# Stacking a head's three parts with one transfer instead of three, in an attention and feed-forward block

## The edit

The rows of a head are no longer stacked as three blocks of 16 but interleaved: row 3d+s holds part s of element d. `kT` and `qT` become one tile each, with three slots side by side on the free axis (keys: high, low, high; queries: high, high, low). The second high copy is made by a new VectorE step, `high_again` (`h` in the order). The source of a stack transfer is then 16 partitions with all three slots, its target 48 consecutive partitions, so `stack_heads` issues two transfers for a group and chunk instead of six, after copy and low part are both there; the waits for them count 2 instead of 6. The wide weights and the sign columns of group 0 are laid out in the interleaved order. The third slots take more SBUF, and the scratch for dynamic DMA is set to 1024. The list `ORDER` is another one.

```diff
-    nc = bass.Bass("TRN2", target_bir_lowering=False)
+    nc = bass.Bass("TRN2", target_bir_lowering=False, dynamic_dma_scratch_size=1024)
...
-        kT = [sb(f"kT_{n}", [P, NC, 2, CH], F32R) for n in ("hi", "lo")]
-        qT = [sb(f"qT_{n}", [P, NC, 2, QCH], F32R) for n in ("hi", "lo")]
+        kT = sb("kT", [P, NC, 3, 2, CH], F32R)
+        qT = sb("qT", [P, NC, 3, 2, QCH], F32R)
...
-                raw, to, into, slots, width = ((qT, Qs, q_in, ((0, 1), (2,)), QCH), (kT, Ks, k_in, ((0, 2), (1,)), CH))[what]
-                for h in range(2):
-                    sp.wait_ge((proj_hi, proj_lo)[h], projected(what, c, 1))
-                    for slot in slots[h]:
-                        for half in range(2):
-                            row = 64 * half + 2 + DH * slot
-                            sp.dma_start(to[row:row + DH, 2 * g:2 * g + 2, width * c:width * (c + 1)].bitcast(F32),
-                                         raw[h][64 * half + g:64 * half + 64:NG, c].bitcast(F32)).then_inc(into[c][g], 16)
+                raw, to, into, width = ((qT, Qs, q_in, QCH), (kT, Ks, k_in, CH))[what]
+                sp.wait_ge(proj_dup, PROJECTIONS.index((what, c)) + 1)
+                sp.wait_ge(proj_lo, projected(what, c, 1))
+                for half in range(2):
+                    row = 64 * half + 2
+                    sp.dma_start(to[row:row + 3 * DH, 2 * g:2 * g + 2, width * c:width * (c + 1)].bitcast(F32),
+                                 raw[64 * half + g:64 * half + 64:NG, c].bitcast(F32)).then_inc(into[c][g], 16)
...
-                        pe.wait_ge(k_in[half_q][g], 16 * 6)
-                        pe.wait_ge(q_in[half_q][g], 16 * 6)
+                        pe.wait_ge(k_in[half_q][g], 16 * 2)
+                        pe.wait_ge(q_in[half_q][g], 16 * 2)
...
-                copy(wide[0][:, what].rearrange("p k a (f c) -> p (k a f) c", f=2)[:, :, 2:ROWS].rearrange("p b (r d) -> p b r d", r=3),
-                     w_raw[:, what].rearrange("p k (b d g) -> p (k b) d g", b=4, g=NG)[:, :, :, 0].rearrange("p b (r d) -> p b r d", r=1)
-                     .to_broadcast([P, 4 * KC, 3, DH])).then_inc(i_whi, 1)
+                copy(wide[0][:, what].rearrange("p k a (f c) -> p (k a f) c", f=2)[:, :, 2:ROWS].rearrange("p b (d r) -> p b d r", r=3),
+                     w_raw[:, what].rearrange("p k (b d g) -> p (k b) d g", b=4, g=NG)[:, :, :, 0].rearrange("p b (d r) -> p b d r", r=1)
+                     .to_broadcast([P, 4 * KC, DH, 3])).then_inc(i_whi, 1)
...
+            def high_again(what, c):
+                raw, slot = ((qT, 1), (kT, 2))[what]
+                dve.wait_ge(proj_hi, projected(what, c, 1))
+                nc.vector.tensor_copy(raw[:, c, slot], raw[:, c, 0].bitcast(F32)).then_inc(proj_dup, 1)
```

More of the change, by code:

```diff
@@ L56 @@
 ORDER = """
[L57 to L68, removed]
+e0 f3 s0 e1 s1 n0 n1 w1 B0 q0 B1 q1 e2 f0 w0 s2 i1 J1-0 h1-0 f1 n2 i0 w2 J0-0 h0-0 s3 I1 n3 f2 C0 I0 K0 K1 P0 P1 M0-0 C1
@@ new lines @@
+M0-1 M0-2 B2 B3 q2 M1-0 K2 q3 K3 K4 J1-1 X0 P2 P3 M1-1 S0 M1-2 S1 C2 M2-0 h1-1 J0-1 S2 X1 K5 V0 V1 h0-1 S3 M2-1 S4 V2 M2-2
+C3 S5 M3-0 S6 K6 V3 K7 M3-1 X2 M3-2 Tw13-0 V4 K8 K9 S7 O0 S8 S9 V5 M4-0 Tw13-1 Tw13-2 V6 M4-1 X3 K10 Tw13-3 M4-2 S10 M4-3 V7
+S11 M4-4 V8 K11 K12 S12 M4-5 M4-6 V9 C4 S13 O1 K13 V10 V11 S14 M5-0 M5-1 V12 Tw13-4 K14 X4 M5-2 O2 K15 S15 K16 K17 S16 K18
+V13 S17 K19 M5-3 V14 V15 M5-4 K20 Tw13-5 S18 M5-5 V16 Tw13-6 S19 M5-6 A0 S20 M6-0 K21 Two-0 V17 V18 C5 S21 M6-1 O3 S22 M6-2
+S23 K22 M6-3 Tw13-7 V19 V20 M6-4 M6-5 A1 H0 X5 H1 M6-6 W0 R0-0 S24 Tfly-0 C6 M7-0 K23 V21 V22 S25 K24 Tfly-3 M7-1 R0-1 K25
@@ new lines @@
+S26 V23 Tfly-2 Tfly-1 Z0-0 M7-2 Tfly-4 K26 K27 K28 R0-2 K29 S27 K30 X6 K31 V24 V25 S28 K32 M7-3 S29 V26 R0-3 V27 R0-4 Tfly-5
+S30 K33 S31 M7-4 K34 V28 K35 S32 M7-5 V29 S33 O4 V30 R0-5 V31 S34 M7-6 S35 V32 Tfly-6 V33 Z0-1 S36 S37 C7 Tfly-7 K36 V34 V35
+R0-6 K37 S38 X7 K38 O5 L0 K39 K40 V36 S39 S40 Tfly-8 V37 K41 V38 S41 K42 S42 V39 U0-0 A2 Tfly-9 S43 S44 K43 V40 V41 S45 K44
+S46 V42 K45 V43 S47 O6 V44 V45 V46 K46 K47 Tfly-10 V47 U0-1 Tfly-11 Tw2-0 G0-0 G0-1 O7 U0-2 Tw2-1 U0-3 Tw2-2 A3 U0-4 R1-0
@@ L69 @@
+G0-2 Tw2-3 W1 R1-1 G0-3 R1-2 U0-5 U0-6 Z1-0 G0-4 R1-3 R1-4 G0-5 R1-5 G0-6 Z1-1 U0-7 D0-0 E0-0 G0-7 D0-1 E0-1 R1-6 L1 Y0-0 Q0
+F0-0 F0-1 U1-0 U1-1 G1-0 U1-2 U1-3 G1-1 U1-4 U1-5 G1-2 G1-3 U1-6 U1-7 D1-0 Y0-1 G1-4 D1-1 G1-5 E1-0 E1-1 F1-0 G1-6 G1-7 Y1-0
+F1-1 Q1 Y1-1
 """
@@ L172, in build @@
         w2 = [xT[h][:].rearrange("p k t -> p (k t)").rearrange("p (c d) -> p c d", c=NF) for h in range(2)]
-        aT = [qT[h][:].rearrange("p c m t -> p (c m t)").rearrange("p (k t) -> p k t", k=KC) for h in range(2)]
-        hT = [kT[h][:].rearrange("p c m t -> p (c m t)").rearrange("p (j t) -> p j t", j=NF) for h in range(2)]
+        aT = [qT[:].rearrange("p c s m t -> p (c s m t)")[:, KC * SQ * h:KC * SQ * (h + 1)].rearrange("p (k t) -> p k t", k=KC) for h in range(2)]
+        hT = [kT[:].rearrange("p c s m t -> p (c s m t)")[:, NF * HQ * h:NF * HQ * (h + 1)].rearrange("p (j t) -> p j t", j=NF) for h in range(2)]
         nT = [wqkv[0][:].rearrange("p m k n -> p (m k n)")[:, KC * HQ * h:KC * HQ * (h + 1)].rearrange("p (k t) -> p k t", k=KC) for h in range(2)]
@@ L197, in build @@
         l_st, l_mv, l_ve, l_rs, l_xn, l_T, l_hi, l_lo = (sem(f"l_{n}") for n in ("st", "mv", "ve", "rs", "xn", "T", "hi", "lo"))
-        proj, proj_hi, proj_lo, v_full, v_out = sem("proj"), sem("proj_hi"), sem("proj_lo"), sem("v_full"), sem("v_out")
+        proj, proj_hi, proj_lo, proj_dup, v_full, v_out = (sem(n) for n in ("proj", "proj_hi", "proj_lo", "proj_dup", "v_full", "v_out"))
         k_in = [[sem(f"k_in{n}_{g}") for g in range(NG)] for n in range(NC)]
@@ L408, in maxima @@
                     elif half_q == 0 or g == 0:
-                        pe.wait_ge(k_in[half_q][g], 16 * 6)
-                        pe.wait_ge(q_in[half_q][g], 16 * 6)
-                    else:
-                        pe.wait_ge(k_in[1][g], 16 * 6)
-                        pe.wait_ge(q_in[1][g], 16 * 6)
+                        pe.wait_ge(k_in[half_q][g], 16 * 2)
+                        pe.wait_ge(q_in[half_q][g], 16 * 2)
+                    else:
+                        pe.wait_ge(k_in[1][g], 16 * 2)
+                        pe.wait_ge(q_in[1][g], 16 * 2)
                 wait_for_banks(("M", u, k))
@@ L601, in output_hi @@
                     for g in range(1, NG):
-                        act.wait_ge(q_in[0][g], 16 * 6)
+                        act.wait_ge(q_in[0][g], 16 * 2)
                     for g in range(NG):
-                        act.wait_ge(q_in[1][g], 16 * 6)
+                        act.wait_ge(q_in[1][g], 16 * 2)
                 act.wait_ge(a_T, n + 1)
@@ L614, in hidden_hi @@
                     for g in range(1, NG):
-                        act.wait_ge(k_in[0][g], 16 * 6)
+                        act.wait_ge(k_in[0][g], 16 * 2)
                     for g in range(NG):
-                        act.wait_ge(k_in[1][g], 16 * 6)
+                        act.wait_ge(k_in[1][g], 16 * 2)
                 elif j == 0:
@@ L683, in keys_or_queries_hi @@
                         act.wait_ge(proj, projected(what, c, m))
-                        copy(kT[0][:, c, m], banks[:, m, :]).then_inc(proj_hi, 1)
+                        copy(kT[:, c, 0, m], banks[:, m, :]).then_inc(proj_hi, 1)
                 else:
                     act.wait_ge(proj, projected(what, c, 1))
-                    copy(qT[0][:, c], banks[:, :, 0:QCH]).then_inc(proj_hi, 2)
+                    copy(qT[:, c, 0], banks[:, :, 0:QCH]).then_inc(proj_hi, 2)
             def fill(part):
@@ L771, in keys_or_queries_lo @@
                         dve.wait_ge(proj_hi, projected(what, c, m))
-                        minus_hi(kT[1][:, c, m], banks[:, m, :], kT[0][:, c, m]).then_inc(proj_lo, 1)
+                        minus_hi(kT[:, c, 1, m], banks[:, m, :], kT[:, c, 0, m]).then_inc(proj_lo, 1)
                 else:
                     dve.wait_ge(proj_hi, projected(what, c, 1))
-                    minus_hi(qT[1][:, c], banks[:, :, 0:QCH], qT[0][:, c]).then_inc(proj_lo, 2)
+                    minus_hi(qT[:, c, 2], banks[:, :, 0:QCH], qT[:, c, 0]).then_inc(proj_lo, 2)
+            def high_again(what, c):
+                raw, slot = ((qT, 1), (kT, 2))[what]
+                dve.wait_ge(proj_hi, projected(what, c, 1))
+                nc.vector.tensor_copy(raw[:, c, slot], raw[:, c, 0].bitcast(F32)).then_inc(proj_dup, 1)
             def reduce_maxima(u, k):
@@ L895, in _ @@
             last.then_inc(wide_zero, 1)
-            step = {"s": first_stats, "n": first_norm, "B": x_lo, "q": queries_x_lo, "I": direct_stacked, "J": keys_or_queries_lo,
+            step = {"s": first_stats, "n": first_norm, "B": x_lo, "q": queries_x_lo, "I": direct_stacked, "J": keys_or_queries_lo, "h": high_again,
                     "M": reduce_maxima, "C": join_maxima, "P": keep_values, "O": normalise,
@@ L917, in wide_lo @@
```

(8 more changed lines are left out.)

## The computation

```python
def attention(x, Wq, Wk, Wv, Wo, bo):
    q, k, v = ((x @ W.T).reshape(B, S, 16, 16).transpose(0, 2, 1, 3) for W in (Wq, Wk, Wv))
    scores = einsum('bhqd,bhkd->bhqk', q, k) / sqrt(16)
    attn = softmax(where(causal, scores, -inf))
    return einsum('bhqk,bhkd->bhqd', attn, v).transpose(0, 2, 1, 3).reshape(B, S, D) @ Wo.T + bo

def ffn(x, W1, W2, W3):
    hidden = silu(x @ W1.T) * (x @ W3.T)
    return fwht(hidden) @ W2.T          # fwht: Walsh-Hadamard over the 1024, times 1/32

x = x + layernorm(attention(layernorm(x)))
x = x + layernorm(ffn(layernorm(x)))
```

## The kernel as it stood

| | |
|---|---|
| measured time, median of 3 (range) | 171.37 us (169.43 to 171.74) |
| profiled execution, own time | 169.99 us |
| its span, slowest core | 168.5 us |
| TensorE busy | 142.8 us (85%) |
| VectorE busy | 106.6 us (63%) |
| ScalarE busy | 93.6 us (56%) |
| GpSimd busy | 84.0 us (50%) |
| mean granted TensorE clock, slowest core | 0.931 |
| transfers issued by SyncE: `Ks` from `kT` | 28 from high and 14 from low, 64 KB each, 2.4 us from issue to landing |
| the same: `Qs` from `qT` | 28 from high and 14 from low, 32 KB each, 2.0 and 1.9 us |
| W2, 1024 KB | 11.5 us from issue to landing |

### Its profile

How to read it: one execution, slowest core, us unless ns; L and a number is a source line. 1 busy time by engine, 2 the same in 40 slices (tenths; PEclk the granted TensorE clock), 3 DMA queues, 4 the chain that set the end, 5 groups by cost and what they waited for, 6 DMA issues and landing times.

```text
span 168.5 us, 4294 instructions; the slowest of 8 cores (159.2 to 168.5 us)
## 1 busy us (share of the span) xinstructions
PE 142.8 (85%) x1344; PEld 107.5 (64%) x1344; DVE 106.6 (63%) x203; ACT 93.6 (56%) x158; POOL 84.0 (50%) x151
## 2 busy tenths in 40 slices
PE   5766996989890999999916999999999998999970
PEld 2345885766650655565505775666779997899960
DVE  6856959845660577989980089884304689667533
ACT  5994743464744605698700668898976531344400
POOL 6489740003240580465630086897998475125611
PEclk9999999999997555999985899999999999999996
DMA  3740212121589222224990000000000000000101
GB/s 110 200 127 31 73 43 95 47 82 64 112 302 258 89 71 81 71 71 85 99 314 7 0 4 0 4 0 6 0 4 2 4 2 0 0 4 0 62 4 62
DMA packets 9349, 10.90 MB, mean 65 GB/s; under 512 B 1776, under 2 KB 7472, under 8 KB 9328
## 3 DMA queue, kind: packets, MB, share of 16 engines
q1 hardware_dynamic: 9328, 10.63, 22.6%
HBM read 5.97 MB, written 0.52 MB: 39 GB/s over the span
## 4 chain that ended last, share of the span: by engine, by line
PE 38%; SPq 35%; issue 9%; DMA 7%; DVE 4%; ACT 3%; POOL 1%; DVEq 1%; POOLq 0%; ACTq 0%
SPq L280 32%; PE ps L325 15%; DMA stage<-w2T 7%; PE ps L466 6%; PE ps L448 5%; PE ps L532 4%; PE ps L543 3%; ACT Ks L561 2%; PE ps L420 1%; PE ps L435 1%; POOL wqkv_lo L910 1%; DVE mp L787 1%; DVE hid L866 1%; PE ps L508 1%; PE ps L479 1%
## 5 line engine op out<-in xcount | busy, mean ns | idle before, releaser
L787 DVE TENSOR_REDUCE mp<-ps 128x2 f32<-128x1024 f32 x32 | 38.3, 1221 | 22.6 <-PE ps L426 20.1
L568 ACT ACTIVATE Pt<-ps 128x1024 f32<-128x1024 f32 (+3 forms) x48 | 37.7, 815 | 13.0 <-PE ps L448 12.8
L991 POOL TENSOR_SCALAR_AFFINE_SELECT Pt<-Pt 128x256 f32<-128x256 f32 x32 | 12.9, 415 | 28.3 <-ACT Pt L568 28.0
L420 PE MATMUL ps<-Ks,Qs 64*128 64x512 f32 (+1 forms) x96 | 22.8, 479 | 4.7 <-ACT Pt L568 4.2
L448 PE MATMUL ps<-Qs,Ks 64*128 64x256 f32 (+3 forms) x192 | 21.9, 315 | 1.0 <-DVE mp L787 0.7
L466 PE MATMUL ps<-Pt,Vg 128*32 128x256 f32 (+3 forms) x384 | 22.5, 347 | 0.0
L325 PE MATMUL ps<-wqkv_hi,w_hi 128*128 128x256 f32 x128 | 22.1, 286 | 0.1
L448 PEld LDWEIGHTS ps<-Qs,Ks 64*128 64x128 f32 x192 | 15.6, 196 | 10.0 <-issue 8.7
L325 PEld LDWEIGHTS ps<-wqkv_hi,w_hi 128*128 128x128 f32 x128 | 18.1, 191 | 0.4 <-issue 0.2
L910 POOL TENSOR_TENSOR kT_lo<-hid,kT_hi 128x256 fp32r<-128x256 f32 x16 | 11.8, 743 | 12.6 <-ACT kT_hi L561 12.5
L420 PEld LDWEIGHTS ps<-Ks,Qs 64*128 64x128 f32 x96 | 10.8, 209 | 9.4 <-issue 8.6
(11 more groups left out here) (131 smaller groups left out, 286.5 us busy)
## 6 DMA issues: line engine op xcount, KB each, us to landing
Ks<-kT_hi SPq DMA_DIRECT2D x28, 64.0 KB, 2.4
stage<-x SPq DMA_DIRECT2D x4, 256.0 KB, 5.3
stage<-w1T SPq DMA_DIRECT2D x1, 1024.0 KB, 7.7
stage<-w3T SPq DMA_DIRECT2D x1, 1024.0 KB, 10.8
stage<-w2T SPq DMA_DIRECT2D x1, 1024.0 KB, 11.5
Ks<-kT_lo SPq DMA_DIRECT2D x14, 64.0 KB, 2.4
Qs<-qT_hi SPq DMA_DIRECT2D x28, 32.0 KB, 2.0
xq_s<-xq SPq DMA_DIRECT2D x1, 512.0 KB, 9.2
```

The lines of the kernel that those rows point to most:

```text
L420: mm = nc.tensor.matmul(banks[:, half, at:at + w], Qs[rows, 2 * g + pp, i * P:(i + 1) * P], Ks[rows, 2 * g + pp, k0:k0 + w], start=True, s ...
L568: nc.scalar.activation(Pt[:, t % PBUF, :, 0:w].rearrange("p (a f) q -> p f a q", f=2), ring(("S", t))[:, :, 0:2 * w].rearrange("p f (a q) ...
L787: nc.vector.tensor_reduce(mp[:, 2 * pair:2 * pair + 2, slot], banks, AX.X, ALU.max, negate=True).then_inc(m_red, 1)
L991: nc.gpsimd.affine_select(out=diagonal, in_=diagonal, compare_op=ALU.is_ge, fill=0.0, base=1, pattern=[[0, HG], [2, P // 2]], channel_mult ...
```

## Timing with the edit

Change in run time: -4.8%.

The change made the kernel faster: 163.97 us (162.17 to 165.63, four runs) against 171.5 us (169.43 to 171.74), ratio 0.952, 95% interval 0.938 to 0.966. The profiled execution took 162.17 us, its slowest core 160.6 us (168.5 before). The ratios leave out executions in which one die was slowed against the other, so they differ a little from the ratio of the medians.

A forecast was written before the change was run, and what follows sets the result against it. The prediction took SyncE's transfer queue, which makes TensorE wait, to bound the kernel. Waits of 9 us plus 8 us of lower clock, less 7 us lost to VectorE and short waits, left 10 us: 161 us, between 156.5 and 167.5.

The forecast's parts named there:

- 0.6 us for an issue: SyncE's transfer queue: issues are served one after another, each taking about 0.6 us, for 32 KB as for 64 KB.
- 17 us for the 28: Stack transfers on SyncE's queue: one transfer for three leaves 28 issues, about 17 us, where 84 needed some 52 us.
- both waits: TensorE at the second half's first unit (3.97 us) and at the Hadamard step (4.96 us): both go, 9 us.
- the first gap: Start of the second half: TensorE's 3.97 us without work, with stack data still to land, was to go.
- the lower clock behind it: TensorE from 50 to 70 us, granted clock 0.66: its 15.45 us of work would take about 5.2 us less.
- the forecast of 10 us: Whole kernel: of 17 us from waits and lower clock, 10 us were to remain as gain, giving 161 us.
- the deduction of 7 us: VectorE, busy 16.94 of 20 us in the second stretch: row maxima become the limit; 7 us lost there and to short waits.
- The copies: Four added copies on VectorE: at 0.69 us for a 128x512 subtraction, they cost at most 4 us.
- The sum: Whole kernel: 9 us of waits plus 8 us from full clock make 17 us, of which 7 us are lost.

## Afterwards

### Why the prediction was right, and which step missed

It said 161 us, between 156.5 and 167.5, for a kernel of 171.4 us; measured were 163.97 us, 4.8% less than before.

**The main cause: 84 stack transfers stood in one queue ahead of what TensorE needed, the load of w2T above all.** Transfers are issued one after another by one engine, mostly 0.6 us each whatever their size, and the load of w2T (the weights W2 for the Hadamard step) came last, at 78.15 us of a 168.5 us span. It landed as TensorE had stood still for 4.96 us. Earlier the second chunk's stack, in the same queue, had let it stand still for 3.97 us. From the Hadamard step to the end the work is a fixed length: 76.7 to 76.9 us on every core after the change. With 28 transfers w2T went out at 61.91 us, the step started 6.1 us earlier (83.85 against 89.93 us on the slowest cores) and ran at full clock (1.96 us for eight matmuls against 3.75 us). Cutting the new kernel's transfers in three again, with everything else kept, gave 173.65 us; the fewer transfers with the old list of units gave 160.79 us; the new list without them 172.05 us (the kernel before took 170.01 us beside them). So the fewer transfers made the whole gain. The forecast said 0.6 us for an issue, 17 us for the 28 and that both waits go; the 28 took 20 us, and both waits went.

The Trainium skill (DMA: Bandwidth & Descriptors, "Rules for kernel authors") advises to coalesce many small transfers, "under 64 KB you're paying mostly overhead". This case agrees and goes beyond: at 64 KB as at 192 KB an issue took 0.6 us, and the larger one landed only 0.8 us later.

**The step that missed: the first gap and the lower clock behind it were priced too high.** The forecast counted 9 us of waiting in two gaps (4.0 and 5.0 us) and 8 us of lower clock (5.2 us from 50 to 70 us, 1.0 and 2.0 us in the two stretches of 20 us behind), 17 us, and then took 7 us off for VectorE and new short waits. The kernel with 28 transfers and the old list runs the same units in the same order as the kernel before, so each term can be measured. Here is the stretch from the first unit of the second half to TensorE's arrival at the Hadamard step, on the slowest core before and on the slowest one with 28 transfers (PE, PEld, DVE, ACT, POOL, granted clock, DMA):

```profile
54.53:84.97 30.44, 29.39 (x298) 17.37 (x298) 24.87 (x28) 18.99 (x30) 16.66 (x28) 0.80 0.38 87
...
53.45:80.37 26.92, 25.15 (x298) 14.83 (x298) 24.84 (x28) 18.75 (x30) 16.66 (x28) 1.00 0.38 93
```

The stretch starts only 1.1 us earlier, not 4.0. TensorE no longer waits 3.97 us there, but it comes there 2.4 us later: it has waited 1.40 us for VectorE ahead of the first maxima, and this core lost some clock behind that wait (0.90 over 20 to 30 us, 1.00 before). The stretch itself is 3.5 us shorter, where the lower clock was priced at 6.2 us: the forecast let TensorE's busy time shrink by as much as the clock was short, but the same 298 matmuls took 29.39 us at 0.80 and 25.15 us at full clock, 14% less and not 20%. Then 4.6 us of the wait for w2T go, and 2.2 us behind the step. Together that is 11.4 us of the slowest core's span (168.5 to 157.1) instead of 17, and 9.2 us of the measured time (170.01 to 160.79). That the forecast of 10 us came out near this is partly luck: the deduction of 7 us, meant for another place, happened to cover the 5.8 us by which the terms were too high.

**What neither gap alone is worth.** The start of the Hadamard step is the later of two things, the landing of w2T and TensorE's own progress. The trace of the kernel before has a core on which the first gap is missing: core 4 waited 0.61 and 0.31 us around 50 us, kept the full clock until 70 us, reached the Hadamard step at 81.42 us, 3.6 us before the slowest core did, and then waited 7.43 us for w2T. Its span was 168.1 us, against 168.5 us on the core with the first gap. Its busy time by stretch (PE, PEld, DVE, ACT, POOL, granted clock, DMA):

```profile
50.00:60.00 10.00, 7.90 (x98) 4.64 (x90) 8.44 (x8) 6.26 (x11) 6.29 (x12) 1.00 0.26 82
60.00:70.00 10.00, 9.58 (x119) 6.02 (x120) 8.98 (x15) 7.68 (x13) 4.78 (x10) 1.00 0.22 72
```

And its timeline at the Hadamard step:

```profile
88.85 3.75 PE L543 MATMUL ps<-stage,had_s 128*128 128x256 f32 x8 [7.43 <-DMA stage<-w2T]
```

Loading w2T earlier in the kernel before, with the first gap left in, gave 166.31 us and showed the second limit behind the first: TensorE no longer waited for the load, but on the slowest core came to the step only at 88.8 us, after the first gap and 34.0 us at a mean clock of 0.68. So the load alone was worth 3.7 us, and both together 9.2 us. That the first gap alone would be worth next to nothing is read from core 4; no run took away that gap alone.

**The deduction had the wrong place.** VectorE was to be the next limit between 70 and 90 us. In the stretch above it is busy 24.84 of 26.92 us and TensorE 25.15, at full clock, and TensorE stands still for 1.8 us in all: both are nearly full, and neither holds the other up for long. VectorE cost time earlier, ahead of the first maxima. The copies were priced at 4 us at most and took 3.9 us in all on the changed kernel's slowest core, but unevenly. The first copy of the keys took 2.22 us and the second 0.69 us, for the same shape. Here are both in the timeline of VectorE (start, duration):

```profile
15.19 2.22 DVE L780 CAST kT<-kT 128x1024 fp32r<-128x1024 f32 x1
...
43.91 0.69 DVE L780 CAST kT<-kT 128x1024 fp32r<-128x1024 f32 x1
```

And the timeline of GpSimd around the first and the second:

```profile
14.97 1.00 POOL L915 TENSOR_TENSOR w_lo<-Pt,w_hi 128x384 fp32r<-128x384 f32 x1
15.91 0.96 POOL L946 MEMSET Ks<- 128x1024 f32 x1
16.82 1.43 POOL L915 TENSOR_TENSOR w_lo<-Pt,w_hi 128x384 fp32r<-128x384 f32 x1
...
43.96 0.84 POOL L915 TENSOR_TENSOR mcat<-mp,mcat 128x4 fp32r<-128x4 f32 x2
```

The long copy lies beside GpSimd work that was already running, the short one started just before the GpSimd work beside it. The Trainium skill (SBUF — State Buffer, "Who interferes with whom") states that a VectorE copy in a two-port mode and a GpSimd instruction exclude each other on a shared port pair, and that the later one waits whole. These durations agree with the exclusion, but not with a wait for the running instruction alone: the long copy ended at 17.41 us, after a memset of GpSimd that started only at 15.91 us, and the GpSimd subtraction behind it took 1.43 us where one of the same shape had taken 1.00.

**What was not foreseen: the new kernel loses clock early.** The sum assumed that TensorE would run at full clock once the gaps were gone. In the new kernel the first maxima wait 2.25 us for VectorE. Both parts of the change make them wait: with the new list alone it is 0.71 us, with 28 transfers, copies and the old list 1.40 us, and in the kernel before there is no such wait. Here is the wait of the new kernel in the timeline of TensorE, slowest core:

```profile
26.22 0.39 PE L420 MATMUL ps<-Ks,Qs 64*128 64x256 f32 x2 [2.25 <-DVE Qs L764]
```

And the stretch behind it on a core that kept its clock (core 0) and on one that did not (core 1), in the same columns of busy time by stretch, the clock before the last two:

```profile
30.00:42.00 12.00, 10.41 (x88) 8.39 (x84) 8.29 (x11) 6.27 (x11) 1.74 (x8) 1.00 0.51 177
...
30.00:42.00 12.00, 11.43 (x77) 9.09 (x75) 6.88 (x10) 6.02 (x11) 1.05 (x5) 0.80 0.61 177
```

The two cores that kept the full clock throughout ended at 155.9 us. Five others were granted 0.80 to 0.92 in this stretch, a sixth 0.83 over 20 to 30 us. Five of these six ended at 156.8 to 158.3 us, 0.9 to 2.4 us later. The slowest ended at 160.6 us: it has a further gap of 1.68 us at 70 us, in which the profile shows nothing that TensorE waited for, and a clock of 0.83 behind it. Since the slowest core sets the time, that is 4.7 us between the kernel at full clock and the one measured, 2.3 us of it without a known cause, and enough for the 3 us by which the forecast was too low. That the wait at 24 us is the cause of the early loss was made likely, not shown: with 12 filler matmuls in it the wait was 0.76 us and the clock over 20 to 30 us 1.00 on seven of eight cores, and over all traces more cores lose clock where the wait is longer, but the time could not be compared.

### What to carry to other kernels

Count the issues on a transfer queue before the bytes: here 56 fewer issues, mostly of 0.6 us, moved the last load in the queue by 16 us. Before pricing a wait, ask which later event it runs into: a step that needs two things starts with the later one, so taking away one delay is worth no more than the distance to the other (3.7 us here), and a core on which one of them happens to be missing shows it without an experiment. Do not price a lower clock by the whole shortfall: the same matmuls took 29.39 us at 0.80 and 25.15 us at full clock. If the last load in a queue ends a wait, try first to issue it earlier; one moved load gave 2.3% where the whole restructuring gave 4.8%.

### What the runs showed of the hardware that I had not expected

- An issue of SyncE takes 0.6 us in most rows for 32, 64, 96 and 192 KB alike (two pairs of the changed kernel took 2.37 and 3.00 us), and a transfer between parts of SBUF of 192 KB lands 3.2 us after it, one of 64 KB 2.4 us.
- A VectorE copy of 128x1024 took 0.69 us when it started before the GpSimd work beside it and 2.22 us when it started after; with the old list a copy half as large, which takes 0.41 us, took 2.99 us.
- The same load of 1024 KB (w2T), issued at 76.0 to 78.4 us on eight cores of one execution, landed after 6.5 us on one core and after 9.1 to 12.3 us on the others.
- A granted clock of 0.81, between the two levels of half and full, was held from about 38 us to the end on two cores in the profiled execution of the changed kernel on the second chip; in six more of its eight executions there two to eight cores had a mean clock of 0.82 to 0.85. Ten of eleven executions of the kernel before on that chip took 169.2 to 170.6 us, with no core under 0.90. The Trainium skill (TensorE: Matmul & The Clock Gate, "Seeing it yourself") states a limit of 13/16 of the clock for a whole die. The level agrees (0.81), the extent does not always: in that profiled execution cores 6 and 7 have 0.81 from 110 to 130 us and cores 4 and 5, of the same die, 1.00.
